# A graph layer with residual and normalisation: the eighth row block of each dense chunk moves from VectorE to ScalarE

## The edit

ScalarE normalises all eight row blocks: the second call of its `normalise` covers blocks 4 to 7. VectorE's `normalise` is gone, and with it the semaphore `y_ready_v` and its two waits.

```diff
-ACT_ROWS = 7
...
-        y_ready_v = sem("y_ready_v")
...
             def store_dense(c):
                 sp.wait_ge(y_ready, c + 1)
-                sp.wait_ge(y_ready_v, c + 1)
...
                 for r in range(r0, r1):
                     last = act.activation(YN[:, c % NYN, r, :], Y[:, c % NY, r, :], ACT.Identity,
                                           bias=NM[:, c % NLN, r:r + 1], scale=RS[:, c % NLN, r:r + 1])
-                if r1 == ACT_ROWS:
+                if r1 == R:
                     last.then_inc(y_ready, 1)
...
                 if 0 <= i - 3 < C:
-                    normalise(i - 3, 4, ACT_ROWS)
+                    normalise(i - 3, 4, R)
                 if 0 <= i - 2 < C:
                     std_of(i - 2)
...
                 if h == 0 and c >= NY:
                     dve.wait_ge(y_ready, c - NY + 1)
-                    dve.wait_ge(y_ready_v, c - NY + 1)
...
-            def normalise(c):
-                dve.wait_ge(rstd, c + 1)
-                if c >= NYN:
-                    dve.wait_ge(y_out[c % NYN], 16 * (c // NYN))
-                for r in range(ACT_ROWS, R):
-                    last = dve.tensor_scalar(YN[:, c % NYN, r, :], Y[:, c % NY, r, :], RS[:, c % NLN, r:r + 1],
-                                             NM[:, c % NLN, r:r + 1], ALU.mult, ALU.add)
-                last.then_inc(y_ready_v, 1)
...
                     scan1(e)
-                if 0 <= i - 3 < C:
-                    normalise(i - 3)
                 if 0 <= i - 1 < C:
                     c2_half(i - 1, 0)
```

## The computation

```python
def conv(x, src, dst, edge_attr, W_msg, W_edge, W_root, b):
    msg = x[src] @ W_msg + edge_attr @ W_edge
    agg = segment_max(msg, dst, num_segments=x.shape[0])
    agg = where(isneginf(agg), 0.0, agg)
    return agg + x @ W_root + b
c1 = leaky_relu(conv(x,  src, dst, edge_attr, W1_msg, W1_edge, W1_root, b1))
c2 = leaky_relu(conv(c1, src, dst, edge_attr, W2_msg, W2_edge, W2_root, b2))
y  = x + c2
out = (y - mean(y, axis=-1)) / sqrt(var(y, axis=-1) + 1e-5)
```

## Baseline

| what | before |
|---|---|
| median of 3 runs (lowest to highest) | 1044.31 us (1042.74 to 1047.2) |
| profiled execution, its own time | 1043.93 us |
| profiled execution, span | 1042.2 us |
| TensorE matmul busy | 902.3 us (87%) |
| VectorE busy | 927.3 us (89%) |
| ScalarE busy | 781.7 us (75%) |
| GpSimd busy | 766.4 us (74%) |
| ScalarE normalising YN (L715), 686 instructions | 265.5 us, mean 460 ns |
| VectorE normalising YN (L904), 98 instructions | median 317 ns |
| last ScalarE / VectorE start on YN | 768.9 us / 766.8 us |

### One profiled run, no edit

The page is one execution under the profiler, slowest core; times in us unless marked ns, Lnnn a source line. Parts: engine busy times, 40 slices in busy tenths (PEclk is TensorE's granted clock), DMA queues, the critical chain, the costliest instruction groups (busy, mean ns, idle before and its releaser), DMA issues.

```text
span 1042.2 us, 22599 instructions
## 1 busy us (share of the span) xinstructions
PE 902.3 (87%) x5835; PEld 649.5 (62%) x5835; DVE 927.3 (89%) x3440; ACT 781.7 (75%) x2114; POOL 766.4 (74%) x793
## 2 busy tenths in 40 slices
PE   4799999999999999999899999999778887787850
PEld 2466666666666666666567667667567676676640
DVE  6899999999999999999899999999889998999970
ACT  3589999999999999998688888888645555555550
POOL 7777777777777777777777776777647777777775
PEclk9899999999999999999899999999989999999985
DMA  8578889989988988987577776776876667767720
GB/s 211 132 201 258 258 236 246 265 231 253 261 226 257 260 231 248 255 230 226 157 234 211 209 224 198 215 220 200 265 205 226 210 203 203 216 204 202 202 95 27
DMA packets 118256, 224.38 MB, mean 215 GB/s; under 512 B 25906, under 2 KB 46002, under 8 KB 118130
## 3 DMA queue, kind: packets, MB, share of 16 engines
q1 hardware_dynamic: 93042, 184.37, 59.5%
q0 software_dynamic: 25088, 38.59, 14.5%
HBM read 135.85 MB, written 87.00 MB: 214 GB/s over the span
## 4 chain that ended last, share of the span: by engine, by line
PE 40%; DVE 27%; issue 10%; DMA 9%; POOL 8%; ACT 4%; SPq 1%; DVEq 0%; ACTq 0%; POOLq 0%
PE p_c L524 8%; PE p_h L496 7%; DMA HD<-z_dst 5%; DVE ST L879 5%; DVE SC L927 4%; POOL YE L435 3%; DVE C L863 3%; POOL XG L435 3%; PE p_dst L579 3%; DVE Y L871 3%; PE p_msg L553 3%; DMA XA<-agg_src 3%; PE p_src L557 3%; PE p_x L504 3%; DVE MV L887 2%
## 5 line engine op out<-in xcount | busy, mean ns | idle before, releaser
L715 ACT ACTIVATE YN<-Y,NM,RS 128x96 f32<-128x96 f32 x686 | 265.5, 460 | 14.0 <-DVE NM L896 14.0
L435 POOL DMA_INDIRECT XG<-table,aggi x196 | 191.8, 979 | 79.1 <-issue 55.7
L475 POOL DMA_INDIRECT out_rows<-YE,outi x196 | 197.3, 1006 | 67.1 <-issue 57.6
L435 POOL DMA_INDIRECT XG<-in_xrows,srci x196 | 187.7, 958 | 60.1 <-issue 59.4
L435 POOL DMA_INDIRECT YE<-in_xrows,dsti x196 | 187.9, 959 | 59.7 <-issue 58.5
L496 PE MATMUL p_h<-XT,wr 128*96 128x512 f32 x306 | 158.4, 599 | 0.8 <-issue 0.8
L879 DVE BATCH_NORM_STATS2 ST<-Y 128x6 f32<-128x96 f32 x784 | 145.3, 247 | 13.6
L524 PEld LDWEIGHTS p_c<-wr,H 128*128 128x128 f32 x880 | 112.3, 194 | 60.3 <-DVE C L863 34.3
L524 PE MATMUL p_c<-wr,H 128*128 128x96 f32 x880 | 120.5, 281 | 16.2 <-DVE C L863 16.2
L927 DVE TENSOR_TENSOR_SCAN SC<-RUN,SC,p_msg 96x512 f32<-96x512 f32 x96 | 121.6, 1267 | 0.5 <-PE p_msg L594 0.5
L762 ACT ACTIVATE HDR<-HD 96x512 f32<-96x512 f32 x49 | 30.8, 629 | 99.9 <-DMA HD<-z_dst 99.9
(11 more groups left out here) (145 smaller groups left out, 2128.3 us busy)
## 6 DMA issues: line engine op xcount, KB each, us to landing
XT<-in_xcols SPq DMA_DIRECT2D x98, 384.0 KB
out_rows<-YN SPq DMA_DIRECT2D x98, 384.0 KB
RUN<-same_run SPq DMA_DIRECT2D x98, 192.0 KB, 4.6
SB<-in_src_flat SPq DMA_DIRECT2D x49, 256.0 KB
root_src<-RT SPq DMA_DIRECT2D x49, 192.0 KB
table<-ROW SPq DMA_DIRECT2D x49, 192.0 KB
z_dst<-HD SPq DMA_DIRECT2D x49, 192.0 KB
agg_src<-XG SPq DMA_DIRECT2D x49, 192.0 KB, 4.0
```

What stands on the lines that cost most here:

```text
L435: pool.indirect_dma_start(out=to, out_offset=None, in_=rows, in_offset=bass.IndirectOffsetOnAxis(ap=idx, axis=0))\
L475: pool.indirect_dma_start(out=out, out_offset=bass.IndirectOffsetOnAxis(ap=outi[:, t:t + 1], axis=0), in_=YE[:, t, :], in_offset=None).the ...
L715: last = act.activation(YN[:, c % NYN, r, :], Y[:, c % NY, r, :], ACT.Identity, bias=NM[:, c % NLN, r:r + 1], scale=RS[:, c % NLN, r:r + 1])
```

## A guess before measuring

It took the ring of TensorE, ScalarE and VectorE as the bound, VectorE setting the pace where TensorE does not. 1044.3 less 11 us (5 beside the edge pass, 6 dense-only) gave 1033, shaded to 1035 us, range 1024 to 1049.

## Timing with the edit

The edit cost 1.0% of the run time.

The change made the kernel slower: 1054.69 us median of 4 runs (1053.09 to 1059.77) against 1045.76 us for the kernel before beside it, a ratio of 1.0103 with a 95% interval of 1.0078 to 1.0128 (the quotient of the two medians, 1.0085, lies within it). The profiled execution took 1053.09 us, its span 1051.3 us.

The account below looks back on a forecast made before the run.

Parts of the forecast that it names:

- ScalarE's addition about fits its waits: Whole kernel: at most 0.46 us more per chunk fits ScalarE's waits, 19.1 us for XDT, 27.5 us for H.
- It comes late in the step, ahead of the standard deviation and the second C eviction: Where ScalarE's added instruction, at most 0.46 us a chunk, stands in each step; no cost was put on it.
- The way to the other side: ScalarE's 0.46 us delays second C, then VectorE and TensorE: 0.15 us in each of 55 steps, 1053 us; slower 0.18.
- 11 us in the sum: Whole kernel: total gain, 5 us beside the first edge pass plus 6 us dense-only, against a ceiling of 23.5 us.
- 5 us from TensorE's idle time: Beside the first edge pass: TensorE idle only 7.86 of 300 us, so 0.09 us gained in each of 55 steps.
- the row on the chain: Beside the edge pass: VectorE's C, directly behind YN, released the next p_c multiply; removing YN wins 0.24 us.
- 6 us were counted: Dense-only steps: 0.14 us gained in each of 43 chunks by taking away VectorE's instruction.
- the 0.24 us a chunk: VectorE's win per chunk, from YN's start at 299.92 to C's at 300.16; 98 of them make the 23.5 us ceiling.
- a faster ring: Dense steps: TensorE multiplies, ScalarE evicts, VectorE finishes and frees the bank for the next multiply; speeding it up was to gain 11 us.

## Afterwards

### Why the prediction was wrong

1035 us were predicted, with a range of 1024 to 1049, and 1054.69 were measured. The main cause is the place of the one added instruction: ScalarE's eighth block was put into the second of its two groups in a step, and what stands behind that group is awaited by another engine. With the same change and only the split of ScalarE's eight blocks altered, five in the first group and three in the second instead of four and four, the kernel took 1038.8 us, ratio 0.9957 (0.994 to 0.9975), where the change had 1.0103 (1.0078 to 1.0128).

**"ScalarE's addition about fits its waits" was the step that failed.** The prediction compared 0.46 us of added work with the total of ScalarE's waits in a step, and put no cost into its sum. The size was not the fault: the added instruction cost 0.37 us of ScalarE's time. But those waits, for TensorE's banks p_dst beside the edge pass and p_src in the dense-only steps, stand behind the first group and ahead of the second, to which the instruction was added. Beside the edge pass the chain goes on ScalarE from XDT, its copy out of p_dst, through the second group to XS, its copy of the gathered source rows; XS releases TensorE's message multiply p_msg, and TensorE's p_dst, further on in its stream, releases the next XDT. A delay in this loop comes round: after the change ScalarE still waited 22.4 us for p_dst (19.1 before), and TensorE waited for XS 40 times (9.8 us in total) where it had waited once. With five blocks in the first group the wait for p_dst fell to 2.6 us and that for XS to one, so the waits could be used, but from ahead of them. VectorE's 45 waits for ScalarE's sign counts (18.7 us) came with the change too, but are not what the loss needs: with ScalarE's extra instruction in the same place and VectorE's work kept there were 4, and the kernel took 1056.04 us. GpSimd's gathers were 7.0 us longer in the change as well, but none of them is on the chain there; what draws them out stays open.

**"It comes late in the step, ahead of the standard deviation and the second C eviction" was noted, and read as harmless.** In the dense-only steps this is where the loss arises. VectorE waited 0.43 us a time for the standard deviation in 16 of the steps there, 6.9 us in total, and 4.0 us were lost net of all that it saved. With the square root moved ahead of the second group, VectorE waited 8.0 us for the second C eviction instead, and the kernel took 1053.21 us.

**The way to the other side had the right direction, and was given too small a chance; that its time came so close was in part luck.** It had ScalarE delaying C until VectorE and then TensorE wait, at 1053 us, from 0.15 us lost in each of the 55 steps beside the edge pass and nothing after them. In the change VectorE waited for ScalarE's C only twice (0.5 us). 7.4 us were lost before the first of VectorE's sums that only the dense-only steps have, with TensorE waiting for XS and not for C, and 4.0 us between the first and the last of these sums, where it counted none; the rest of the profiled execution was 2.3 us shorter.

**The gain was mis-sized too: 11 us in the sum.** With VectorE's eighth block merely left out the kernel took 1039.34 us against 1044.27, 4.9 us. Beside the edge pass the sum had 5 us from TensorE's idle time, and the first of the sums of the dense-only steps came at 524.5 us in that run, 1.8 us sooner than before. GpSimd's gathers leave little room there: their busy time and pauses fill the stretch (301.3 us in 300), and with five blocks in the first group they are 58% of the chain from 40 to 520 us. GpSimd's busy share alone, 228 of 300 us, hides this, since it pauses 0.30 us after every gather. With the block merely left out they are only 21% of the chain, so for that run they explain the missing gain in part. TensorE's 15.4 us of waits for VectorE's C, which the row on the chain stood for, were only 14 waits, and 13.7 us of them were still there without VectorE's work: they belong to a few steps, not to each.

In the dense-only steps 6 us were counted and 0.5 to 1.7 us measured (232.7 us from the first to the last of those sums with the block left out and 231.5 with five blocks first, against 233.2). In the steps read in the trace the 0.24 us a chunk could not be had because ScalarE was close behind: without VectorE's block its reciprocal RS started 0.03 us after ScalarE's standard deviation had ended, where it had 0.27 us before, and a step took 5.50 us in place of 5.59. Between the two profiled executions (spans of 1042.2 and 1035.8 us) 4.1 of the 6.4 us lie in the tail, whose length varied from 278.6 to 283.8 us between the profiled executions though no work of it had changed. How much of the 4.9 us belongs there was not settled.

The Trainium skill, in Perfetto Trace Analysis, section Identifying the Most-Contended Engine, says to take occupancy for VectorE, ScalarE and GpSimd and to work on the engine that has most. This trace agrees only in part: VectorE was the busiest of the three with 89%, and relieving it was worth 4.9 of 1044.27 us, while GpSimd, at 74% over the span, had no free time in the stretch from 40 to 340 us.

### What to carry to other kernels

An idle time can take work only if the work stands ahead of it in the engine's own order, and if what ends the wait does not itself depend on that work: look at what stands behind the added instruction and which engine waits for it, not at the sum of waits. When work moves between engines, try the places in the receiving stream before judging the move; here one index, with no change in work, was worth about 15 us. And before counting on a faster ring, add every engine's pauses to its busy time and look for one that is full, then ask the chain of waits whether it is the limit: GpSimd was full in the slower kernel too.

### What was not expected of the hardware

GpSimd's gathers come one every 1.25 us, 0.944 us of work and a pause of 0.30 us that waits for nothing in the trace, so an engine that shows 76% busy had no free time. ScalarE's 128x96 instruction took 457 ns (the median before) and four in a row 1.53 us, so they started 0.36 us apart ((1.53 - 0.46) / 3). ScalarE reached 290.89 us busy of 300 in the kernel with five blocks first, an overlap counted once, and that kernel was the faster one.
